# The second half's new cell moved ahead of the first half's full h in a step of an LSTM on VectorE

## The chip, the cores and the metric

The kernel runs on one core of one Trainium2 chip, in one launch. The metric is device microseconds of that core, from the start to the end of the program. One profiled execution gives the trace; its own time stands beside its span below.

## What is computed

The input x is (8, 1024, 512). Two layers follow each other, each added to its input. The first is a mixer without recurrence over time: two 512 by 512 matrices with a Gelu between them and a rank-8 correction for each of the 8 samples, made from a conditioning vector. The second is an LSTM over 1,024 steps of time, with a state of 8 by 512:

```python
def step(carry, xz_t):
    prev_h, prev_c = carry
    z = xz_t + prev_h @ Wh
    ai, af, ao, ag = jnp.split(z, 4, axis=1)
    i = jax.nn.sigmoid(ai)
    f = jax.nn.sigmoid(af)
    o = jax.nn.sigmoid(ao)
    g = jnp.tanh(ag)
    next_c = f * prev_c + i * g
    next_h = o * jnp.tanh(next_c)
    return ((next_h, next_c), next_h)
```

Step t+1 needs next_h of step t, so the 1,024 steps form one serial chain.

## The kernel before

A first block loads the weights, builds the low-rank factors and splits Wh into two halves of 16 bits, `wh_hi` and `wh_lo`. The second block is the main one, and the change lies in it. All work is ordered by hand: each engine has its own program, and waits on semaphores (`wait_ge`) tie the programs together. An engine takes its instructions in the order written, so a wait holds everything behind it.

Time is cut into 32 blocks (`NBLK`) of 32 steps (`TB`). TensorE runs a loop of 8 turns over 4 blocks, VectorE and ScalarE a loop of 16 turns over 2 blocks.

The 512 channels of a step are cut into two halves of 256, called `half` 0 and 1. Each half goes through this chain, once in a step:

1. `recur` (TensorE, L773) multiplies h by Wh into `z_bank[half]`. h is held as two 16-bit parts in `h_st`, a high and a low one. Four matmuls, one for each 32-row strip, make one group; each step has 16 such groups.
2. `to_lanes` (VectorE, L930) transposes the bank into `zt`; `sum_parts` (L936) adds the two parts into `z`.
3. `gates` (ScalarE, L845) takes tanh of all gates into `gt`; `out_gate` (L850) scales the output gate into `os`.
4. `cell_parts` (VectorE, L942) makes f*c and i*g into `parts`; `new_cell` (L949) adds them into the cell, which lies in `gt`.
5. `cell_tanh` (ScalarE, L856) takes tanh of the cell into `tc`.
6. `h_high` (VectorE, L957) writes os*tc, rounded to 16 bits, into `h_st`. `h_full` (L964) writes the same product in 32 bits into `hs`, which is a part of `arena`. `h_rest` (L972) takes the high part from the full value and writes what is left as the low part into `h_st`; its end raises `h_ok[half]`, for which TensorE waits.

`h_rest` waits for the end of the `h_full` of its half (`h32_ok`), `new_cell` for the end of the `cell_parts` of its half (`parts_ok`), and `h_high` for `cell_tanh` (`tc_ok`). `h_full` of half 0 also waits for a seed that ScalarE writes long before (`seed_ok`), and computes that wait's value in VectorE's sequencer.

ScalarE has its own fixed order in a step (L873 to L880): gates of half 0, the next seed of half 0, output gate 0, gates 1, cell tanh 0, the next seed of half 1, output gate 1, cell tanh 1.

TensorE has this order in a step (L807 to L816): first two matmuls of the next projection (`project`, L762) and three terms of the mixer of a later block (`mix`, L689 to L739), which need no state of this step. Then

```python
pe.wait_ge(h_ok[0], t + 1)
recur(s % 4, 0, (0, 1))
pe.wait_ge(seed_ok[1], t + 1)
recur(s % 4, 1, (0,))
pe.wait_ge(h_ok[1], t + 1)
recur(s % 4, 0, (2, 3), stop=True).then_inc(z_ps[0], 1)
recur(s % 4, 1, (1,))
recur(s % 4, 1, (2, 3), stop=True).then_inc(z_ps[1], 1)
```

So the low part of half 0 opens six groups, that of half 1 the next ten, and the fourth of these ten ends the bank for which `to_lanes(0)` waits.

VectorE's own step stands at L1014 to L1029, with the jobs for other blocks (taking a projection, L924; turning x and y; the mixer's products) ahead of `to_lanes(0)`. The functions that the diff touches follow with their line numbers.

Of the kernel before, what the change touches and what calls it, by code (L numbers as in the profile page):

```python
# [24 lines left out]
def lowrank_mixer_then_lstm(nc, x, cond, base_up, base_down, ln_gamma, ln_beta, W1, bias1,  # L25
# [36 lines left out]
    with ExitStack() as ctx:  # L62
# [530 lines left out]
        with nc.Block() as block:  # L593
# [289 lines left out]
            def _(dve):  # L883
                def turn_x(m, B, buf, nth):

                    if B == 0:
                        dve.wait_ge(ld_x[buf], 16 * KC * nth)
                        if not isinstance(m, int) or m > 1:
                            dve.wait_ge(x2_ok, m * KC - KC)
                    nc.vector.transpose(xT[buf][:, B, :].rearrange("p (b t) -> p b t", b=NB),  # L890
                                        xn[:, buf].rearrange("p b (r B) -> p B b r", B=KC)[:, B]).then_inc(xT_ok, 1)

                def turn_y(n, i):
                    dve.wait_ge(y_scaled, n * KC + (i + 1))
                    if i % 2 == 0:
                        dve.wait_ge(y_free[i // 2], n + 1)
                    nc.vector.transpose(y_n[i // 2][:, 2 * P * (i % 2):2 * P * (i % 2 + 1)].rearrange("p (b r c) -> p b c r", b=2, c=KC),
                                        y_t.rearrange("p (b c t) -> p b c t", b=2, c=KC)).then_inc(y_ok, 1)

                def mix(m, buf, s):  # L900
                    if s == UM_AT + 1:
                        dve.wait_ge(um_ps, m + 1)
                        nc.vector.tensor_tensor(um, mix_out(4)[:, 0:TOK].rearrange("p (b t) -> p b t", t=TB), own[:],
                                                ALU.mult).then_inc(um_ok, 1)
                    if s == VM_AT + 1:
                        dve.wait_ge(vm_ps, m + 1)
                        nc.vector.tensor_tensor(vm, mix_out(9)[:, 0:TOK].rearrange("p (b t) -> p b t", t=TB), own[:],
                                                ALU.mult).then_inc(vm_ok, 1)
                    for B in range(KC):
                        if s == X2_AT[B]:  # L910

                            dve.wait_ge(out_ps, m * KC + (B + 1))
                            nc.vector.scalar_tensor_tensor(  # L913
                                out=x2s[:, bass.ds((m & (XS - 1)) * KC + B, 1), :].rearrange("p a (t b) -> p (a b) t", b=NB),
                                in0=xT[buf][:, B, :].rearrange("p (b t) -> p b t", b=NB), scalar=2.0 * H_SCALE,
                                in1=mix_out(10 + B)[:, 0:TOK].rearrange("p (b t) -> p b t", b=NB), op0=ALU.mult,
                                op1=ALU.add).then_inc(x2_ok, 1)

                def take_projection(u, buf, q, sent):

                    dve.wait_ge(proj_ps, u + 1)
                    if sent is not None:
                        dve.wait_ge(ld_seed[buf], 16 * KC * sent)
                    nc.vector.scalar_tensor_tensor(  # L924
                        out=xz_ev[buf], in0=proj_bank[buf][:], scalar=w_scale[:, 0:1],
                        in1=bias_r[:, D * q:D * (q + 1)], op0=ALU.mult, op1=ALU.add).then_inc(ev_ok, 1)

                def to_lanes(half, t):
                    dve.wait_ge(z_ps[half], t + 1)
                    nc.vector.transpose(zt[half][:].rearrange("p a b -> p (a b)"),  # L930
                                        z_bank[half][:, 0:256]).then_inc(zt_ok[half], 1)

                def sum_parts(half, turn, t):
                    dve.wait_ge(zt_ok[half], t + 1)
                    low = (turn + 1) % 4
                    nc.vector.tensor_tensor(z[half][:], zt[half][:, :, NB * turn:NB * (turn + 1)],  # L936
                                            zt[half][:, :, NB * low:NB * (low + 1)], ALU.add).then_inc(z_ok[half], 1)

                def cell_parts(half, t):

                    dve.wait_ge(gt_ok[half], t + 1)
                    nc.vector.scalar_tensor_tensor(out=parts[half][:], in0=gt[half][:, 0:4, :], scalar=1.0,  # L942
                                                   in1=gt[half][:, 6:10, :], op0=ALU.add,
                                                   op1=ALU.mult).then_inc(parts_ok[half], 1)

                def new_cell(half, t):

                    dve.wait_ge(parts_ok[half], t + 1)
                    nc.vector.scalar_tensor_tensor(out=cell2[half], in0=parts[half][:, 2:4, :], scalar=0.5,  # L949
                                                   in1=parts[half][:, 0:2, :], op0=ALU.mult,  # L950
                                                   op1=ALU.add).then_inc(cell_ok[half], 1)

                def h_high(half, turn, t):

                    ch = slice(2 * half, 2 * half + 2)
                    dve.wait_ge(tc_ok[half], t + 1)
                    nc.vector.tensor_tensor(h_st[:, turn, ch, NB * turn:NB * (turn + 1)], os_[half][:], tc[half][:], ALU.mult)  # L957

                def h_full(half, pos, t):

                    ch = slice(2 * half, 2 * half + 2)
                    if half == 0:
                        dve.wait_ge(seed_ok[half], t + 2)
                    nc.vector.tensor_tensor(hs[:, pos, ch, :], os_[half][:], tc[half][:],  # L964
                                            ALU.mult).then_inc(h32_ok[half], 1)

                def h_rest(half, pos, turn, t):

                    ch = slice(2 * half, 2 * half + 2)
                    low = (turn + 1) % 4  # L970
                    dve.wait_ge(h32_ok[half], t + 1)
                    nc.vector.tensor_tensor(h_st[:, turn, ch, NB * low:NB * (low + 1)], hs[:, pos, ch, :],  # L972
                                            h_st[:, turn, ch, NB * turn:NB * (turn + 1)],
                                            ALU.subtract).then_inc(h_ok[half], 1)
# [27 lines left out]
                with nc.Fori(0, NBLK // 2, engines=[mybir.EngineType.DVE], hint_back_edge=True) as r:  # L1002
                    for blk in range(2):
                        n = 2 * r + blk
                        for s in range(TB):
                            t = n * TB + s
                            pos = blk * TB + s
                            if s in TURN_X_AT:
                                turn_x(n + 3, TURN_X_AT.index(s), 1 - blk, r + (2 + blk))
                            if s % KC == 0:  # L1010
                                ahead = KC + s // KC
                                take_projection(n * (2 * KC) + ahead, ahead & 1, ahead % KC, n * KC + ahead // 2)
                            mix(n + 2, blk, s)
                            if s % YT == YT - 2:  # L1014
                                turn_y(n, s // YT)
                            to_lanes(0, t)
                            sum_parts(0, s % 4, t)
                            to_lanes(1, t)
                            cell_parts(0, t)
                            sum_parts(1, s % 4, t)  # L1020
                            new_cell(0, t)
                            cell_parts(1, t)
                            h_high(0, (s + 1) % 4, t)
                            h_full(0, pos, t)
                            new_cell(1, t)
                            h_rest(0, pos, (s + 1) % 4, t)
                            h_high(1, (s + 1) % 4, t)
                            h_full(1, pos, t)
                            h_rest(1, pos, (s + 1) % 4, t)  # L1029
# [29 lines left out]
```

## Time and profile before

| what | value |
|---|---|
| median of the runs | 3997.61 us (2 runs, 3994.57 to 4000.65) |
| the profiled execution's own time | 3997.18 us |
| its span, first to last instruction | 3995.4 us |
| mean granted TensorE clock | 0.994 |
| TensorE matmul busy | 3879.4 us, 97% of the span |
| TensorE weight load busy | 2750.1 us, 69% |
| VectorE busy | 3037.7 us, 76% |
| ScalarE busy | 1746.4 us, 44% |
| GpSimd busy | 275.7 us, 7% |

PE is TensorE's matmul, PEld its weight load, DVE VectorE, ACT ScalarE, POOL GpSimd, SP SyncE. A busy share is the time in which at least one instruction of the engine ran; the ends of matmuls are modelled, so a busy PE need not be one at its limit. VectorE and ScalarE start an instruction before the one ahead of it has ended, so their rows overlap.

### The profile page before, as it was taken

How to read it: one execution, taken by the hardware profiler on the slowest of the kernel's cores; microseconds unless marked ns; L12 is line 12 of the kernel's file. 1: busy time of each engine (PE TensorE's matmuls, PEld its weight loads, DVE VectorE, ACT ScalarE, POOL GpSimd, SP SyncE). 2: the span in 40 equal slices, each digit the busy share in tenths (PEclk: the TensorE clock that was granted, in tenths of full speed). 3: DMA queues.
4: the chain of work that ended last, by engine and by line, in shares of the span. 5: the costliest groups of instructions: out<-in, count | busy, mean ns of one | idle time of the engine just before them, and what ended most of it. 6: DMA issues, size and time to landing. Idle time of an engine off the chain costs nothing.

```text
span 3995.4 us, 183445 instructions
## 1 busy us (share of the span) xinstructions
PE 3879.4 (97%) x74808; PEld 2750.1 (69%) x74808; DVE 3037.7 (76%) x15234; ACT 1746.4 (44%) x8337; POOL 275.7 (7%) x287
## 2 busy tenths in 40 slices
PE   6799999999999999999999999999999999999998
PEld 2577776777777777677777777677777777767775
DVE  6377777777777777777777777777777777777776
ACT  0044444444444444444444444444444444444443
POOL 1000000000000000000000000000000000000001
PEclk9999999999999999999999999999999999999999
DMA  9311111111111111111111111111111111111111
GB/s 384 112 29 30 31 29 30 28 28 32 32 30 29 27 31 30 31 31 29 32 26 27 32 32 29 30 27 32 29 31 30 29 32 27 27 31 32 30 30 27
DMA packets 141990, 162.50 MB, mean 41 GB/s; under 512 B 26296, under 2 KB 96952, under 8 KB 140000
## 3 DMA queue, kind: packets, MB, share of 16 engines
q1 hardware_dynamic: 137808, 145.37, 13.5%
q8 instruction: 597, 9.78, 1.0%
q0 software_dynamic: 608, 4.26, 0.3%
q14 instruction: 241, 1.97, 0.2%
q10 hardware_dynamic: 2736, 1.12, 0.1%
HBM read 65.13 MB, written 17.30 MB: 21 GB/s over the span
## 4 chain that ended last, share of the span: by engine, by line
PE 81%; DVE 7%; ACT 6%; issue 2%; POOL 0%; DVEq 0%; ACTq 0%; DMA 0%; SPq 0%; POOLq 0%
PE bank L773 44%; PE bank L762 22%; PE bank L734 6%; PE bank L703 5%; ACT bank L831 3%; DVE zt L930 2%; ACT gt L845 2%; PE bank L739 2%; PE bank L708 1%; DVE z L936 1%; DVE arena L924 1%; ACT os L850 1%; DVE arena L964 1%; DVE parts L942 1%; DVE h_st L972 1%
## 5 line engine op out<-in xcount | busy, mean ns | idle before, releaser
L773 PE MATMUL bank<-wh_hi,h_st 128*32 128x256 f16 x32768 | 1866.4, 274 | 32.7 <-DVE h_st L972 15.9
L773 PE MATMUL bank<-wh_lo,h_st 128*32 128x256 f16 x32768 | 1856.4, 273 | 6.0 <-issue 6.0
L845 ACT ACTIVATE gt<-z 128x64 f32<-128x64 f32 x2048 | 512.0, 250 | 2043.5 <-DVE z L936 2043.5
L762 PE MATMUL bank<-wx_m,arena 128*128 128x512 f32 x2088 | 1169.7, 644 | 0.7 <-DVE arena L913 0.7
L930 DVE STREAM_TRANSPOSE zt<-bank 128x256 f32<-128x256 f32 x2048 | 920.9, 450 | 328.1 <-PE bank L773 316.4
L773 PEld LDWEIGHTS bank<-wh_hi,h_st 128*32 128x32 f16 x32768 | 870.8, 96 | 319.3 <-DVE h_st L972 221.8
L831 ACT ACTIVATE bank<-arena,turn_mask 128x256 f32<-128x256 f32 x2050 | 943.0, 460 | 30.4 <-DVE arena L998 30.4
L773 PEld LDWEIGHTS bank<-wh_lo,h_st 128*32 128x32 f16 x32768 | 879.1, 97 | 13.2
L942 DVE SCALAR_TENSOR_TENSOR parts<-gt 128x32 f32<-128x32 f32 x2048 | 392.8, 192 | 243.8 <-ACT gt L845 243.8
L936 DVE TENSOR_TENSOR z<-zt 128x64 f32<-128x64 f32 x2048 | 463.0, 226 | 35.2
L957 DVE TENSOR_TENSOR h_st<-os,tc 128x16 f16<-128x16 f32 x2048 | 356.1, 174 | 159.8 <-ACT tc L856 159.8
L762 PEld LDWEIGHTS bank<-wx_m,arena 128*128 128x128 f32 x2088 | 312.0, 188 | 226.2 <-issue 225.3
L856 ACT ACTIVATE tc<-gt 128x16 f32<-128x16 f32 x2048 | 424.3, 207 | 3.8 <-DVE gt L949 3.8
L703 PEld LDWEIGHTS bank<-arena,based 128*128 128x128 f32 x2176 | 310.3, 192 | 159.1 <-issue 159.1
L734 PEld LDWEIGHTS bank<-arena,baseu 128*128 128x128 f32 x2176 | 309.7, 191 | 158.9 <-issue 158.9
L850 ACT ACTIVATE os<-gt 128x16 f32<-128x16 f32 x2048 | 407.2, 199 | 0.0
L972 DVE TENSOR_TENSOR h_st<-arena,h_st 128x16 f16<-128x16 f32 x2048 | 357.6, 175 | 37.7 <-issue 2.8
L653 POOL TENSOR_TENSOR arena<-arena 128x256 f32 (+1 forms) x132 | 147.7, 1119 | 3345.9 <-DVE arena L964 3343.6
L964 DVE TENSOR_TENSOR arena<-os,tc 128x16 f32<-128x16 f32 x2048 | 351.8, 172 | 0.0
L949 DVE SCALAR_TENSOR_TENSOR gt<-parts 128x16 f32<-128x16 f32 x2048 | 343.2, 168 | 3.6 <-issue 3.6
L703 PE MATMUL bank<-arena,based 128*128 128x128 f32 x2176 | 332.5, 277 | 0.0
L734 PE MATMUL bank<-arena,baseu 128*128 128x128 f32 x2176 | 331.9, 276 | 0.0
(102 smaller groups left out, 1440.8 us busy)
## 6 DMA issues: line engine op xcount, KB each, us to landing
arena<-arena SPq DMA_DIRECT2D x1040, 64.0 KB, 2.0
arena<-in_L_cond_W_dram SPq DMA_DIRECT2D x16, 2048.0 KB, 13.5
arena<-in_x_dram SPq DMA_DIRECT2D x144, 128.0 KB, 3.2
out_dram<-arena SPq DMA_DIRECT2D x264, 64.0 KB, 1.7
arena<-in_L_cond_Wh_dram SPq DMA_DIRECT2D x4, 1024.0 KB, 16.5
arena<-in_L_cond_Wx_dram POOLq DMA_DIRECT2D x4, 1024.0 KB, 13.5
arena<-in_L_cond_b_dram ACTq DMA_DIRECT2D x1, 1024.0 KB, 5.4
arena<-in_L_cond_W_dram SPq DMA_DIRECT2D x1, 1024.0 KB, 9.2
```

The lines of the kernel that those rows point to most:

```text
L703: nc.tensor.matmul(mix_out(5 + lc)[:, tokens], based[:, term, lc * P:(lc + 1) * P], xT[buf][:, term, tokens], start=(term == 0), stop=False)
L734: nc.tensor.matmul(mix_out(10 + B)[:, tokens], baseu[:, term, B * P:(B + 1) * P], midT[:, term, tokens], start=(term == 0), stop=False)
L762: mm = nc.tensor.matmul(proj_bank[buf][:], tokens, wx_m[:, kb, D * q:D * (q + 1)], start=(kb == 0), stop=(kb == KC - 1))
L773: mm = nc.tensor.matmul(z_bank[n_half][32 * q:32 * q + 4 * NB, 0:256], h_st[:, parity, kb, :], wh_v[part][:, kb, :, q, 64 * n_half:64 * n_ ...
L831: nc.scalar.activation(z_bank[half][:, 0:256], seeds[:, s // 4 % 8, half, :], ACT.Identity, scale=turn_mask[:, s % 4:s % 4 + 1]).then_inc( ...
L845: nc.scalar.activation(gt[half][:, 0:8, :], z[half][:], ACT.Tanh, scale=gate_s).then_inc(gt_ok[half], 1)
L850: nc.scalar.activation(os_[half][:], gt[half][:, 4:6, :], ACT.Copy, bias=0.5 * H_SCALE, scale=0.5 * H_SCALE)
L856: nc.scalar.activation(tc[half][:], cell2[half], ACT.Tanh, scale=0.5).then_inc(tc_ok[half], 1)
L930: nc.vector.transpose(zt[half][:].rearrange("p a b -> p (a b)"), z_bank[half][:, 0:256]).then_inc(zt_ok[half], 1)
L936: nc.vector.tensor_tensor(z[half][:], zt[half][:, :, NB * turn:NB * (turn + 1)], zt[half][:, :, NB * low:NB * (low + 1)], ALU.add).then_in ...
L942: nc.vector.scalar_tensor_tensor(out=parts[half][:], in0=gt[half][:, 0:4, :], scalar=1.0, in1=gt[half][:, 6:10, :], op0=ALU.add, op1=ALU.m ...
L972: nc.vector.tensor_tensor(h_st[:, turn, ch, NB * low:NB * (low + 1)], hs[:, pos, ch, :], h_st[:, turn, ch, NB * turn:NB * (turn + 1)], ALU ...
```

## The change

VectorE's call of `new_cell(1, t)` moves up by one place, from behind `h_full(0, pos, t)` to ahead of it. No instruction is added or removed, no operand changes, and the other engines' programs stay as they are.

```diff
                             new_cell(0, t)
                             cell_parts(1, t)
                             h_high(0, (s + 1) % 4, t)
+                            new_cell(1, t)
                             h_full(0, pos, t)
-                            new_cell(1, t)
                             h_rest(0, pos, (s + 1) % 4, t)
                             h_high(1, (s + 1) % 4, t)
                             h_full(1, pos, t)
```

## Rows read from the trace of the kernel before

**Rows 1.** The page: the chain that ended last, share of the span by engine.
```profile
PE 81%; DVE 7%; ACT 6%; issue 2%; POOL 0%; DVEq 0%; ACTq 0%; DMA 0%; SPq 0%; POOLq 0%
```

**Rows 2.** The waits: engine, line, waited-for: us in total, times, longest us.
```profile
PEld bank L773 <- DVE h_st L972: 221.8, 959, 1.1
```

**Rows 3.** One line's instructions: L773, the weight loads, first and last start.
```profile
L773 PEld LDWEIGHTS bank<-wh_hi,h_st x32768: 92/97/97, 205.1 to 3977.4; 128*32 128x32 f16 x200
```

**Rows 4.** VectorE in one step, by time: start us, us, instruction, [idle before].
```profile
2003.19 0.19 DVE L942 SCALAR_TENSOR_TENSOR parts<-gt 128x32 f32<-128x32 f32 x1 [0.24 <-ACT gt L845]
2003.30 0.17 DVE L957 TENSOR_TENSOR h_st<-os,tc 128x16 f16<-128x16 f32 x1
2003.39 0.18 DVE L964 TENSOR_TENSOR arena<-os,tc 128x16 f32<-128x16 f32 x1
2003.49 0.17 DVE L949 SCALAR_TENSOR_TENSOR gt<-parts 128x16 f32<-128x16 f32 x1
2003.61 0.17 DVE L972 TENSOR_TENSOR h_st<-arena,h_st 128x16 f16<-128x16 f32 x1
2003.93 0.18 DVE L957 TENSOR_TENSOR h_st<-os,tc 128x16 f16<-128x16 f32 x1 [0.16 <-ACT tc L856]
2004.03 0.17 DVE L964 TENSOR_TENSOR arena<-os,tc 128x16 f32<-128x16 f32 x1
2004.23 0.17 DVE L972 TENSOR_TENSOR h_st<-arena,h_st 128x16 f16<-128x16 f32 x1
```

**Rows 5.** TensorE in the same step, by time: two weight loads, then matmuls.
```profile
2003.83 0.10 PEld L773 LDWEIGHTS bank<-wh_hi,h_st 128*32 128x32 f16 x4 [0.20 <-DVE h_st L972]
...
2004.46 0.10 PEld L773 LDWEIGHTS bank<-wh_hi,h_st 128*32 128x32 f16 x4
...
2003.00 0.83 PE L703 MATMUL bank<-arena,based 128*128 128x128 f32 x6
...
2004.39 0.28 PE L773 MATMUL bank<-wh_lo,h_st 128*32 128x256 f16 x4
2004.50 0.28 PE L773 MATMUL bank<-wh_hi,h_st 128*32 128x256 f16 x4
```

**Rows 6.** Steps with other TensorE work ahead: a block's first and its eighteenth.
```profile
561.92 0.17 DVE L972 TENSOR_TENSOR h_st<-arena,h_st 128x16 f16<-128x16 f32 x1
...
562.15 0.10 PEld L773 LDWEIGHTS bank<-wh_hi,h_st 128*32 128x32 f16 x4 [0.33 <-DVE h_st L972]
...
1450.73 0.17 DVE L972 TENSOR_TENSOR h_st<-arena,h_st 128x16 f16<-128x16 f32 x1
...
1451.00 0.10 PEld L773 LDWEIGHTS bank<-wh_hi,h_st 128*32 128x32 f16 x4
```

**Rows 7.** Groups by line, VectorE: xcount, busy us, mean ns, idle before, releasers.
```profile
L942 DVE SCALAR_TENSOR_TENSOR parts<-gt 128x32 f32<-128x32 f32 x2048 | 392.8, 192 | 243.8 <-ACT gt L845 243.8
L972 DVE TENSOR_TENSOR h_st<-arena,h_st 128x16 f16<-128x16 f32 x2048 | 357.6, 175 | 37.7 <-issue 2.8
```

**Rows 8.** VectorE in the next step, by time.
```profile
2006.85 0.19 DVE L942 SCALAR_TENSOR_TENSOR parts<-gt 128x32 f32<-128x32 f32 x1 [0.24 <-ACT gt L845]
...
2007.26 0.17 DVE L972 TENSOR_TENSOR h_st<-arena,h_st 128x16 f16<-128x16 f32 x1
```

**Rows 9.** ScalarE in the first step, by time: output gates, gates and cell tanh.
```profile
2002.81 0.20 ACT L850 ACTIVATE os<-gt 128x16 f32<-128x16 f32 x1
2002.91 0.24 ACT L845 ACTIVATE gt<-z 128x64 f32<-128x64 f32 x1
...
2003.57 0.20 ACT L850 ACTIVATE os<-gt 128x16 f32<-128x16 f32 x1
2003.69 0.21 ACT L856 ACTIVATE tc<-gt 128x16 f32<-128x16 f32 x1
```

**Rows 10.** VectorE where its loop turns back, by time.
```profile
441.63 0.75 DVE L924 SCALAR_TENSOR_TENSOR arena<-bank,w_scale,bias_r 128x512 f32<-128x512 f32 x1 [0.82 <-issue]
```

## The prediction
> **What bounds the kernel now.** I read the chain of waits first, then the table of waits, then one step by time, engine by engine. The chain puts 81% of the span on TensorE [rows 1]. Taken alone, that says that TensorE sets the time and that a move on VectorE is free. The table of waits says otherwise: 959 times TensorE's weight load sat idle until `h_rest` on VectorE, 221.8 us in all [rows 2]. There are 1,024 steps, so in 959 of the 1,023 passages from one step to the next TensorE is waiting for h, and in the other 64 it is not.
>
> The step by time shows which h. `h_rest` of half 0 starts at 2003.61 and lasts 0.17, so it ends at 2003.78 [rows 4]; the first weight load on h starts at 2003.83, after 0.20 of idle time [rows 5]. That is 0.05 behind the end. In a block's first step TensorE had been idle longer, 0.33, and the load still comes 0.06 behind the end (561.92 + 0.17, then 562.15) [rows 6]. The distance to the end of `h_rest` stays and the idle time varies, so the `h_rest` is the releaser. In the block's eighteenth step the load comes 0.10 behind the end (1450.73 + 0.17, then 1451.00) and no idle time stands on it [rows 6]: there TensorE's own queue is later, by some 0.045.
>
> Once released, TensorE runs six groups for the first half of h, 0.11 apart, the sixth at 2004.39; the seventh needs `h_rest` of half 1 and starts at 2004.50, again 0.11 later [rows 5]. Its weights are loaded at 2004.46, later than the usual place one group ahead, but the row of matmuls has no hole. So half 1 is just in time, and half 0 sets the step: parts 1, `h_full` 0, `h_rest` 0, sixteen groups, transpose, gates, and round again. A mean step is (3977.4 - 205.1) / 1,023 = 3.69 us [rows 3].
>
> **The change, part by part.** Nothing is added or removed; five calls of VectorE matter, four of which change neighbours. I take three measures from the rows.
>
> First, the pitch of short instructions that do not wait for each other: `h_high` 0, `h_full` 0 and `new_cell` 1 start at 2003.30, 2003.39 and 2003.49, so 0.095 apart, although each lasts 0.17 [rows 4].
>
> Second, the distance where one needs the other's end: in half 1 `h_full` starts at 2004.03 and `h_rest` at 2004.23, 0.20 apart with nothing between [rows 4]. The idle time ahead of `h_rest` is 37.7 - 2.8 = 34.9 us in all, which over the 1,024 second halves is 0.034 from the end of the one to the start of the other [rows 7].
>
> Third, the same distance in half 0: 2003.39 to 2003.61, 0.22, with `new_cell` 1 between [rows 4]. So before the change `new_cell` 1 lies in the gap that `h_rest` 0 has to wait through anyway. Its price now is about nothing.
>
> Moved ahead of `h_full` 0 it leaves that gap empty and takes a slot on the way to `h_rest` 0. The new times, in the step of [rows 4]: `h_high` 0 stays at 2003.30, since it waits for ScalarE. `new_cell` 1 could start 0.095 later, at 2003.395, but needs the end of `cell_parts` 1, which now lies only two places ahead: 2003.19 + 0.192 (its mean [rows 7]) + 0.034 = 2003.416. `h_full` 0, queued behind that wait, follows a pitch later, at 2003.511, in place of 2003.39. `h_rest` 0 follows 0.206 later (0.172 and 0.034), at 2003.717, in place of 2003.61: 0.107 late. The next step gives 2006.85 + 0.192 + 0.034 + 0.095 + 0.206 = 2007.377 in place of 2007.26, 0.117 late [rows 7, 8]. I take 0.112. What is queued behind is nothing else until `h_high` 1, which waits for ScalarE until 2003.93 and so has room.
>
> No row shows `new_cell` 1 in its new place, so I bound it. From below: the wait for `cell_parts` costs nothing and `h_rest` takes the 0.20 of half 1: 2003.30 + 0.095 + 0.095 + 0.20 = 2003.69, 0.08 late. From above: `h_full` follows `new_cell` by the 0.12 that lies between `new_cell` 1 and `h_rest` 0 now (2003.49 to 2003.61), and `h_rest` follows by 0.22: 2003.416 + 0.12 + 0.22 = 2003.756, 0.146 late. A gain is excluded here: `h_full` 0 cannot start earlier with one more instruction ahead of it. The value taken is nearest to the pitch and the release of short rows of the same form.
>
> What is won on the other side: `new_cell` 1 ends 0.07 sooner. ScalarE's `cell_tanh` 1 starts at 2003.69, behind the output gate at 2003.57; the pitch behind an output gate is 0.10 (2002.81 to 2002.91), so it can start at 2003.67 and no sooner [rows 9]. Half 1 gains 0.02 and was not what TensorE's matmuls were held by, so I count it as nothing. With the first group 0.11 later, its weights will find it waiting no more.
>
> Two kinds of passage pay less. In the 64 where TensorE's queue was 0.045 behind, the loss is 0.067. In the 15 where VectorE's loop turns back, VectorE sat 0.82 idle ahead of the next projection's take-over and then needed 0.75 for it [rows 10], so `to_lanes` 0 is late for VectorE's sake, and a TensorE 0.11 later costs nothing. The sum: 944 x 0.112 = 105.7, 64 x 0.067 = 4.3, 15 x 0, together 110.0 us. The profiled execution took 3997.18, 0.4 from the median of the runs; the forecast is 4107.
>
> A rule of the Trainium skill speaks against this cost. VectorE: DVE Perf Modes, section "The DRAIN you can't avoid", says that the next operation does not start until the pipeline is empty, and that a semaphore between operations costs nothing extra; its section on two instructions with no wait between them lets an operation that isn't held start sooner. Taken by the first sentence, order is free and the time stays. The rows above decide against it here, with 0.095 where there is no dependence and 0.20 where there is one.
>
> **The rivals.** *The order of four is free.* If VectorE ran its short instructions strictly one behind the other, the four from `h_high` 0 to `h_rest` 0 would end at the same time in either order: 3997. For it: four instructions of 0.17 in both orders. Against it: they overlap, by 0.08, wherever no wait stands [rows 4].
>
> *TensorE's own queue sets the start of the groups.* The chain's 81% speaks for it, and the mixer's matmuls, 2003.00 + 0.83, end just where the groups start [rows 1, 5]. Then `h_rest` 0 may come later until its end passes that end by more than 0.05, and the time stays or gains what half 1 gains: 1,023 x 0.02 = 20 us, so 3977; not slower. It decides if those ends are real and the 0.107 fits under them. Against it: the fixed 0.05 to 0.06 behind `h_rest` in steps with different work ahead [rows 5, 6], and a matmul's end is modelled. It needs more than 0.05 of slack in nearly all steps, and only 64 show any.
>
> *Half 1 sets the step.* If the late weights at 2004.46 hold the matmuls back, and ScalarE follows `new_cell` 1 by the whole 0.07, 1,023 x 0.07 = 72 us are won: 3925. Against it: no hole at 2004.50 [rows 5].
>
> *The wait costs nothing.* The 0.08 of the lower bound: 944 x 0.08 + 64 x 0.035 = 77.8, so 4075, just under the 2% line.
>
> **How the numbers follow.** The forecast, slower by more than 2%, has 0.87; the order being free 0.04; TensorE's queue 0.04; the wait at nothing 0.03; half 1 setting the step 0.02. The range goes from the lower bound, 4075, to the upper, 944 x 0.146 + 64 x 0.101 = 144.3, so 4142. The 2% line, about what a measurement of this kernel can tell from no change, lies at 4077.6 above and 3917.7 below. Slower is the forecast's 0.87. Within 2% are the order, the queue, the wait and half of the half-1 case, whose 3925 lies 1.8% below: 0.12. Faster is the other half of that case, 0.01.
>
> **What would show it.** In the changed profile `new_cell` 1 starts some 0.12 behind `h_high` 0, `h_full` 0 another 0.095 and `h_rest` 0 another 0.21 behind that, with nothing between the last two. TensorE's idle time ahead of the first load on h grows from 0.20 to about 0.31 and is still put down to `h_rest`; the seventh group's weights load one group ahead again; ScalarE's `cell_tanh` 1 moves by 0.02 at most. The mean step grows by about 0.108. The prediction is wrong if `h_rest` 0 keeps its distance to `cell_parts` 1, or if it moves and TensorE's first load does not.

## The result and the profile after

The changed kernel takes 4112.62 us (2 runs, 4112.25 to 4113.0) beside 3997.61: a ratio of 1.029, 95% interval 1.0265 to 1.0315. The profiled execution took 4112.25, 115.1 more than that of before. 4107 was predicted.

The page after, its span, busy times and the chain that ended last by engine:

```profile
span 4110.2 us, 183445 instructions
...
PE 3883.7 (94%) x74808; PEld 2814.2 (68%) x74808; DVE 3130.3 (76%) x15234; ACT 1718.4 (42%) x8337; POOL 276.4 (7%) x287
...
PE 38%; DVE 32%; ACT 21%; issue 6%; POOL 0%; ACTq 0%; DVEq 0%; POOLq 0%
```

The instructions are as many as before, and TensorE does the same work; what grew is waiting. The chain that gave TensorE 81% [rows 1] now gives it 38%. Yet TensorE waited for the same `h_rest` before and after; only the wait is 0.12 longer. So the 81% was no evidence that TensorE set the time.

The table of waits (engine, line, waited-for: us in total, times, longest), and the first and last recurrent weight load of the run:

```profile
PEld bank L773 <- DVE h_st L972: 349.8, 1023, 1.0
```

```profile
L773 PEld LDWEIGHTS bank<-wh_hi,h_st x32768: 92/97/97, 200.8 to 4092.2; 128*32 128x32 f16 x200
```

The 959 waits of [rows 2] are now 1,023, every passage from one step to the next, and the idle time grew by 128.0 us. From first to last load the run takes 3891.4 us, where [rows 3] give 3772.3: 119.1 more, 0.116 a passage. The work ahead of the first step happened to end 4.3 sooner; the rest is the 115 measured.

One step of VectorE, by time (start us, us, instruction):

```profile
2067.20 0.19 DVE L942 SCALAR_TENSOR_TENSOR parts<-gt 128x32 f32<-128x32 f32 x1 [0.24 <-ACT gt L845]
2067.31 0.17 DVE L957 TENSOR_TENSOR h_st<-os,tc 128x16 f16<-128x16 f32 x1
2067.43 0.17 DVE L949 SCALAR_TENSOR_TENSOR gt<-parts 128x16 f32<-128x16 f32 x1
2067.53 0.18 DVE L964 TENSOR_TENSOR arena<-os,tc 128x16 f32<-128x16 f32 x1
2067.74 0.17 DVE L972 TENSOR_TENSOR h_st<-arena,h_st 128x16 f16<-128x16 f32 x1
2067.92 0.17 DVE L957 TENSOR_TENSOR h_st<-os,tc 128x16 f16<-128x16 f32 x1
2068.01 0.17 DVE L964 TENSOR_TENSOR arena<-os,tc 128x16 f32<-128x16 f32 x1
2068.21 0.17 DVE L972 TENSOR_TENSOR h_st<-arena,h_st 128x16 f16<-128x16 f32 x1
```

Count from `cell_parts` 1. `h_high` 0 still comes 0.11 behind it. `new_cell` 1 follows at 0.23, held until `cell_parts` 1 has ended, `h_full` 0 at 0.33 in place of 0.20, and `h_rest` 0 at 0.54 in place of 0.42 [rows 4]. The 0.21 between the last two is now empty. Half 1 lost nothing: its `h_rest` stands at 1.01, 0.03 sooner than before.

TensorE's weight loads in the same step, the first and the seventh group's:

```profile
2067.96 0.10 PEld L773 LDWEIGHTS bank<-wh_hi,h_st 128*32 128x32 f16 x4 [0.32 <-DVE h_st L972]
...
2068.52 0.11 PEld L773 LDWEIGHTS bank<-wh_hi,h_st 128*32 128x32 f16 x4
```

The first load comes 0.05 behind the end of `h_rest` 0, as in [rows 5], after 0.32 of idle time in place of 0.20. The seventh loads 0.56 behind the first, where it had been late at 0.63: half 1 is no longer near the path.

ScalarE, the output gate and the cell tanh of half 1:

```profile
2067.58 0.20 ACT L850 ACTIVATE os<-gt 128x16 f32<-128x16 f32 x1
2067.68 0.20 ACT L856 ACTIVATE tc<-gt 128x16 f32<-128x16 f32 x1
```

They are 0.10 apart, so `cell_tanh` 1 is held by ScalarE's own queue, and `new_cell` 1 won it 0.02 of its 0.07 [rows 9].

### The profile page after: what moved, and what is told of

It is laid out like the page before. It is cut to its first block, busy times and chain, and to the rows that moved or that the text cites. A ratio compares the mean times of both kernels' runs of the same rounds, so it can differ in the third digit from the quotient of the medians.

```text
span 4110.2 us, 183445 instructions
## 1 busy us (share of the span) xinstructions
PE 3883.7 (94%) x74808; PEld 2814.2 (68%) x74808; DVE 3130.3 (76%) x15234; ACT 1718.4 (42%) x8337; POOL 276.4 (7%) x287
## 4 chain that ended last, share of the span: by engine, by line
PE 38%; DVE 32%; ACT 21%; issue 6%; POOL 0%; ACTq 0%; DVEq 0%; POOLq 0%
PE bank L773 33%; DVE zt L930 11%; ACT gt L845 9%; ACT bank L831 9%; DVE z L936 6%; DVE parts L942 5%; DVE arena L964 4%; DVE h_st L972 4%; ACT os L850 3%; DVE h_st L957 2%; PE bank L762 2%; PE bank L703 1%; PE bank L734 1%; PE bank L689 0%; PE bank L720 0%
## 5 line engine op out<-in xcount | busy, mean ns | idle before, releaser
L773 PE MATMUL bank<-wh_hi,h_st 128*32 128x256 f16 x32768 | 1866.2, 274 | 148.5 <-DVE h_st L972 50.9
L773 PE MATMUL bank<-wh_lo,h_st 128*32 128x256 f16 x32768 | 1856.2, 273 | 5.1 <-issue 5.1
L773 PEld LDWEIGHTS bank<-wh_hi,h_st 128*32 128x32 f16 x32768 | 875.3, 96 | 372.7 <-DVE h_st L972 349.8
L773 PEld LDWEIGHTS bank<-wh_lo,h_st 128*32 128x32 f16 x32768 | 879.1, 97 | 15.4
L856 ACT ACTIVATE tc<-gt 128x16 f32<-128x16 f32 x2048 | 411.9, 201 | 0.0
L964 DVE TENSOR_TENSOR arena<-os,tc 128x16 f32<-128x16 f32 x2048 | 352.7, 172 | 4.6 <-issue 4.6
## 6 DMA issues: line engine op xcount, KB each, us to landing
arena<-in_x_dram SPq DMA_DIRECT2D x144, 128.0 KB, 3.2
```

What stands on the lines that cost most here:

```text
L773: mm = nc.tensor.matmul(z_bank[n_half][32 * q:32 * q + 4 * NB, 0:256], h_st[:, parity, kb, :], wh_v[part][:, kb, :, q, 64 * n_half:64 * n_ ...
```

## The experiments

The table gives, for every kernel, the median time of its runs; the ratio to the kernel before on the same chip with its 95% interval; the median step, from the start of one `cell_parts` 0 to that of the next over the 1,023 passages of its trace; and the median distance from the start of `cell_parts` 1 to that of `h_rest` 0. Medians leave out the few steps with special work, so they show the edit by itself. Beside the kernels from the third row on, the kernel before took 3994.65 to 3995.89, so the ratios, and not the times, are what to compare between rows.

| kernel | us | ratio (interval) | step, us | `h_rest` 0 behind `cell_parts` 1 |
|---|---|---|---|---|
| before | 3997.61 | 1 | 3.658 | 0.413 |
| changed | 4112.62 | 1.0290 (1.0265 to 1.0315) | 3.780 | 0.535 |
| cell ahead of `h_high` 0 | 4179.45 | 1.0462 (1.0445 to 1.0480) | 3.851 | 0.606 |
| filler in the slot | 4079.78 | 1.0212 (1.0195 to 1.0229) | 3.733 | 0.487 |
| filler in the slot, with the wait | 4130.63 | 1.0338 (1.0322 to 1.0354) | 3.779 | 0.536 |
| changed, filler in the gap | 4122.37 | 1.0322 (1.0305 to 1.0340) | 3.778 | 0.535 |
| cell behind `h_rest` 0 | 4181.33 | 1.0468 (1.0450 to 1.0485) | 3.845 | 0.414 |
| changed, seed 1 last | 4109.39 | 1.0284 (1.0267 to 1.0301) | 3.778 | 0.535 |
| before, seed 1 last | 4046.06 | 1.0125 (1.0108 to 1.0142) | 3.713 | 0.414 |
| before, seed's wait at `cell_parts` 1 | 4065.66 | 1.0177 (1.0163 to 1.0191) | 3.710 | 0.397 |
| changed, seed's wait at `cell_parts` 1 | 4182.04 | 1.0463 (1.0449 to 1.0478) | 3.834 | 0.521 |
| before, seed counted apart | 3976.68 | 0.9954 (0.9940 to 0.9967) | 3.646 | 0.401 |
| changed, seed counted apart | 4089.56 | 1.0239 (1.0225 to 1.0253) | 3.767 | 0.523 |

**Cell ahead of `h_high` 0.**

```diff
+                            new_cell(1, t)
                             h_high(0, (s + 1) % 4, t)
                             h_full(0, pos, t)
-                            new_cell(1, t)
                             h_rest(0, pos, (s + 1) % 4, t)
```

> new_cell 1 stands ahead of h_high 0, the rest as before. Theory (each place on the way to h_rest 0 costs its pitch, and the wait for cell_parts 1 costs what it holds): new_cell 1 starts as in the changed kernel, some 0.23 behind cell_parts 1, h_high 0 comes 0.10 behind it in place of 0.11 behind cell_parts 1, and h_rest 0 lands some 0.21 late; 4200 to 4215 us, with cell_tanh 1 where the changed kernel has it. Rival (all that counts is that the gap ahead of h_rest 0 stands empty): as the changed kernel, 4112. Rival (the order of the four is free): 3998.

It took 4179.45. Both rivals are out, but the size was off: `h_rest` 0 is 0.193 late, not 0.21. VectorE in one step:

```profile
1540.71 0.19 DVE L942 SCALAR_TENSOR_TENSOR parts<-gt 128x32 f32<-128x32 f32 x1 [0.24 <-ACT gt L845]
1540.94 0.18 DVE L949 SCALAR_TENSOR_TENSOR gt<-parts 128x16 f32<-128x16 f32 x1
1541.03 0.17 DVE L957 TENSOR_TENSOR h_st<-os,tc 128x16 f16<-128x16 f32 x1
1541.12 0.17 DVE L964 TENSOR_TENSOR arena<-os,tc 128x16 f32<-128x16 f32 x1
1541.32 0.17 DVE L972 TENSOR_TENSOR h_st<-arena,h_st 128x16 f16<-128x16 f32 x1
```

`new_cell` 1 starts 0.23 behind `cell_parts` 1, as in the changed kernel, and now `h_high` 0 is behind that hold as well. But `h_full` 0 follows `h_high` 0 after 0.085 (median), not 0.095. That difference is taken up again below.

**A filler in the slot.** A product that nobody reads goes into `spare`, in the place that the change gives to `new_cell` 1.

```diff
+                def filler():
+                    nc.vector.tensor_tensor(spare[:], os_[0][:], tc[0][:], ALU.mult)
...
                             h_high(0, (s + 1) % 4, t)
+                            filler()
                             h_full(0, pos, t)
                             new_cell(1, t)
```

> A product of 16 columns that nobody reads stands where the change puts new_cell 1; it waits for nothing. new_cell 1 stays where it was before. Theory (pitch and hold add up, 0.095 to 0.10 and 0.02): only the pitch is paid, h_rest 0 lands 0.09 to 0.10 late, 4085 to 4097 us, 15 to 27 below the changed kernel; new_cell 1 comes 0.10 later than before and cell_tanh 1 with it, which must not matter. Rival (it is the wait for cell_parts 1 that costs): near 3998. Rival (half 1 sets the step as well): cell_tanh 1 later by 0.10 adds to it, over 4130.

It took 4079.78, a little under the range. VectorE in one step:

```profile
1508.38 0.19 DVE L943 SCALAR_TENSOR_TENSOR parts<-gt 128x32 f32<-128x32 f32 x1 [0.23 <-ACT gt L846]
1508.49 0.17 DVE L958 TENSOR_TENSOR h_st<-os,tc 128x16 f16<-128x16 f32 x1
1508.58 0.17 DVE L979 TENSOR_TENSOR spare<-os,tc 128x16 f32<-128x16 f32 x1
1508.66 0.17 DVE L965 TENSOR_TENSOR arena<-os,tc 128x16 f32<-128x16 f32 x1
1508.75 0.17 DVE L950 SCALAR_TENSOR_TENSOR gt<-parts 128x16 f32<-128x16 f32 x1
1508.86 0.17 DVE L973 TENSOR_TENSOR h_st<-arena,h_st 128x16 f16<-128x16 f32 x1
```

From `h_high` 0 to `new_cell` 1 the starts lie 0.26 apart over three pitches. The slot alone makes `h_rest` 0 0.074 late, 60% of the change's 0.122. `new_cell` 1, 0.07 later than before, delays half 1, and the step still grows by 0.075 only.

**The same filler with the wait.**

```diff
-                def filler():
+                def filler(t):
+                    dve.wait_ge(parts_ok[1], t + 1)
                     nc.vector.tensor_tensor(spare[:], os_[0][:], tc[0][:], ALU.mult)
```

> The filler of the second experiment, in the same place, now also waits for cell_parts 1, as new_cell 1 does; it still reads nothing of it. Theory (the part that the second experiment lacked is the hold for cell_parts 1, and neither the form of new_cell nor what it reads): h_full 0 starts 0.22 behind h_high 0 and h_rest 0 0.12 late in place of 0.07, per step as the changed kernel; 4112 to 4128 us with the pauses that the longer loop body showed. Rival (new_cell 1 costs more for its form): as the second experiment, 4075 to 4085.

It took 4130.63, 3 us over the range, and `h_rest` 0 stands at 0.536, within 0.001 of the changed kernel's place. So the other 40%, 0.048, is what the hold for `cell_parts` 1 costs, with all that it delays behind it; neither the form of `new_cell` nor the data that it reads costs anything. The 18 us over the changed kernel do not lie in the ordinary step, whose median is the same within 0.001; the next experiment meets them too.

**The changed kernel with a filler in the gap.**

```diff
                             new_cell(1, t)
                             h_full(0, pos, t)
+                            filler()
                             h_rest(0, pos, (s + 1) % 4, t)
```

> The changed kernel with a product of 16 columns that nobody reads put between h_full 0 and h_rest 0. Theory (that gap is empty since the change and holds one short instruction for nothing): 4108 to 4117 us, h_rest 0 still 0.21 behind h_full 0. Rival (each instruction more on VectorE costs its pitch wherever it stands): 0.095 a step more, some 4205.

It took 4122.37: 5 us over the range, far under the rival's 4205. VectorE, from `h_full` 0 to `h_rest` 0 in one step, and then this kernel's table of waits, where VectorE waited for nothing that the profile shows:

```profile
1521.64 0.18 DVE L965 TENSOR_TENSOR arena<-os,tc 128x16 f32<-128x16 f32 x1
1521.73 0.17 DVE L979 TENSOR_TENSOR spare<-os,tc 128x16 f32<-128x16 f32 x1
1521.85 0.17 DVE L973 TENSOR_TENSOR h_st<-arena,h_st 128x16 f16<-128x16 f32 x1
```

```profile
DVE spare L979 <- issue: 7.6, 32, 0.3
DVE arena L965 <- issue: 4.6, 16, 0.3
```

The filler fits into the 0.21 that `h_rest` 0 waits through, and the ordinary step is no longer than the changed kernel's (3.778, 3.780). That is the place in which `new_cell` 1 stood before the change, and why it was free there. What is over lies at a few fixed places of the loop body, which pause in each of its 16 turns: of the two shown, the changed kernel has the second alone (4.6 us, at its L964). Apart from the loop's turn, and counted in VectorE's instructions from the loop's branch, its sequencer's included, the pauses of this kernel stand at the 86th, 214th, 598th, 726th and 1,110th. In all thirteen kernels they stand at counts of this row, 128 or a multiple of it apart (the 470th and 982nd are the others). So a pause stays at its count, and an edit decides which instruction stands there; one more in each step makes the body longer, 1,135 in place of 1,071, so that it reaches one count more. Why the pauses stand at these counts is open.

**Cell behind `h_rest` 0.** The move the other way.

```diff
                             h_full(0, pos, t)
-                            new_cell(1, t)
                             h_rest(0, pos, (s + 1) % 4, t)
+                            new_cell(1, t)
```

> new_cell 1 moves the other way, behind h_rest 0; the rest as before. Theory (half 1 was just in time): h_rest 0 stays where it was before, new_cell 1 and cell_tanh 1 come 0.20 later, the seventh group waits for h_rest 1, and the step grows by that less the little room that it had, 0.14 to 0.20: 4140 to 4200 us, with TensorE's first load on h where it was. Rival (half 1 has room to spare, so only half 0 counts): 3990 to 4005.

It took 4181.33, as expected. TensorE's weight loads in one step, the sixth and the seventh group's, and the table of waits:

```profile
1539.74 0.11 PEld L773 LDWEIGHTS bank<-wh_lo,h_st 128*32 128x32 f16 x4
...
1540.13 0.10 PEld L773 LDWEIGHTS bank<-wh_hi,h_st 128*32 128x32 f16 x4 [0.28 <-DVE h_st L972]
```

```profile
PEld bank L773 <- DVE h_st L972: 507.8, 1975, 1.1
```

Half 0 is where it was (0.414), and yet TensorE stops twice in a step: 1,975 waits, the second of them at the seventh group. `h_rest` 1 came 0.214 later (medians from `cell_parts` 0: 1.696 and 1.910), and the step grew by 0.187. So half 1 had some 0.03 of room. The old place of `new_cell` 1 was the only one of the four tried that neither half pays for.

**Seed of half 1 last, in the changed kernel and in the kernel before.** On ScalarE:

```diff
-                            next_seed(1, t, s)
                             out_gate(1, t)
                             cell_tanh(1, t)
+                            next_seed(1, t, s)
```

> The changed kernel, and ScalarE takes the output gate 1 and cell tanh 1 ahead of the seed of half 1, so that cell tanh 1 can follow new_cell 1 at once. Theory (half 0 sets the step, half 1 has room): cell_tanh 1 and h_rest 1 start some 0.05 to 0.07 sooner than in the changed kernel as far as VectorE's own order lets them, and the time stays, 4107 to 4120 us. Rival (the change failed because ScalarE's order withheld what half 1 won): 4040 to 4070.

It took 4109.39 in the changed kernel. ScalarE, output gate 1 and cell tanh 1:

```profile
1516.26 0.22 ACT L850 ACTIVATE os<-gt 128x16 f32<-128x16 f32 x1
1516.69 0.22 ACT L856 ACTIVATE tc<-gt 128x16 f32<-128x16 f32 x1 [0.22 <-DVE gt L949]
```

Now `cell_tanh` 1 waits for `new_cell` 1 alone and starts 0.047 sooner than in the changed kernel (median), `h_rest` 1 0.033 sooner, and the step stays, 3.778. What half 1 won is given to half 1, where nobody waits for it.

> The same reordering on ScalarE alone, in the kernel before. Theory: cell_tanh 1 was held by new_cell 1 and not by the seed, so it stays within 0.02 of its place; the seed of half 1 ends some 0.6 later, about when the fifth group needs it; 3990 to 4015 us. Rival (the seed is needed sooner than that): the fifth group waits, over 4030. Rival (half 1 sets the step): under 3985.

In the kernel before it took 4046.06, and the first rival has it: the seed is needed sooner than I had thought. The recurrent line's own list of what TensorE sat idle for has a new entry:

```profile
  ACT bank L831: 76.3, 499
```

`cell_tanh` 1 stayed within 0.002 of its place, as the theory has it, but the fifth group now waits for the seed, by 0.044 (its matmuls start at 1.790 behind `cell_parts` 0 in place of 1.746, medians). I had put the seed's end at about the time of need, and there it is, at 1.738. What I had left out is the distance from a release to TensorE's start: the fifth group starts 0.052 behind the seed's end, much as the first starts 0.05 behind that of `h_rest` 0.

**The seed's wait moved to `cell_parts` 1**, in both kernels. `h_full` 0 waits for t + 2, all else in the step for t + 1, and that sum is an instruction in VectorE's sequencer between `h_high` 0 and `h_full` 0. In the kernel before (duration min/median/max in ns, first and last start):

```profile
L963 DVEq ALU_OP  x1024: 40/40/58, 208.2 to 3979.1; - x171
```

`h_full` 0 starts 0.044 behind the end of that sum (median) in the kernel before, in the changed kernel and with the waiting filler. With the filler that waits for nothing, and with the cell ahead of `h_high` 0, it starts 0.122 behind it: there the sum is done while `h_full` 0 still waits for its turn.

```diff
+                    if half == 1:
+                        dve.wait_ge(seed_ok[0], t + 2)
                     dve.wait_ge(gt_ok[half], t + 1)
                     nc.vector.scalar_tensor_tensor(out=parts[half][:], in0=gt[half][:, 0:4, :], scalar=1.0,
...
-                    if half == 0:
-                        dve.wait_ge(seed_ok[half], t + 2)
```

> The kernel before, with the wait for the seed of half 0 and the sum that makes its value moved from h_full 0 to cell_parts 1, which sits idle for ScalarE anyway. Theory (that sum in VectorE's sequencer is what makes h_full 0 come 0.095 behind h_high 0, where the filler without one came 0.088 behind, and last 175 ns in place of 169): h_rest 0 starts 0.007 to 0.013 sooner in each step, 3982 to 3990 us beside some 3996. Rival (the 0.095 is the pitch behind any instruction that waited): no change, within 3 us.

> The same move of the seed's wait in the changed kernel. Theory: h_full 0 comes 0.092 behind new_cell 1 in place of 0.099, and h_rest 0 0.007 to 0.013 sooner; 4097 to 4105 us. Rival (the pitch behind an instruction that waited is what it is): 4109 to 4115.

They took 4065.66 and 4182.04: both far slower, which neither theory had. VectorE in the kernel before with this edit, `cell_parts` 1 to `h_full` 0:

```profile
1500.57 0.19 DVE L944 SCALAR_TENSOR_TENSOR parts<-gt 128x32 f32<-128x32 f32 x1 [0.31 <-ACT gt L845]
1500.68 0.17 DVE L959 TENSOR_TENSOR h_st<-os,tc 128x16 f16<-128x16 f32 x1
1500.77 0.17 DVE L964 TENSOR_TENSOR arena<-os,tc 128x16 f32<-128x16 f32 x1
```

The path behind `cell_parts` 1 did become shorter, 0.397 in place of 0.413 (0.521 in place of 0.535 in the changed one). But `cell_parts` 1 now has two waits, and it starts 0.07 later behind ScalarE's gates, 0.31 idle in place of 0.24: the trace has a separate wait instruction at the line of the gates' wait, ahead of it, in each step (that line's instructions: duration min/median/max in ns, first and last start):

```profile
L943 DVEq EVENT_SEMAPHORE  x1024: 21/21/21, 205.2 to 4046.9; - x171
```

The moved sum is not what costs: it ends 0.44 ahead of `cell_parts` 1. From the end of the gates to `cell_parts` 1 it is 0.102 in place of 0.033 (medians): 0.036 to the wait instruction, its 0.021, and 0.045 behind it. The edit put its own price on the path. The ordinary step's 0.052 makes 53 of the 70 us; the rest goes with the pauses, two of which stand at `cell_parts` 1 in this longer body.

**The first seed counted apart**, in both kernels: the same sum leaves the path without a second wait. `h_full` 0 now waits for the same number as the rest of the step, and the trace has the sum at the line of the wait ahead of `to_lanes` (L929) in 992 steps.

```diff
-        z_init = sem("z_init")
+        z_init, first_seed = sem("z_init"), sem("first_seed")
...
-                pe.wait_ge(seed_ok[0], 1)
+                pe.wait_ge(first_seed, 1)
...
-                def seed(half, t, s):
+                def seed(half, t, s, told=None):
...
-                                         scale=turn_mask[:, s % 4:s % 4 + 1]).then_inc(seed_ok[half], 1)
+                                         scale=turn_mask[:, s % 4:s % 4 + 1]).then_inc(told or seed_ok[half], 1)
...
-                    seed(half, 0, 0)
+                    seed(half, 0, 0, first_seed if half == 0 else None)
...
-                        dve.wait_ge(seed_ok[half], t + 2)
+                        dve.wait_ge(seed_ok[half], t + 1)
```

> The kernel before, in which the first seed of half 0 is counted on a semaphore of its own, so that h_full 0 waits for the same number as the rest of the step and the sum in VectorE's sequencer leaves the place between h_high 0 and h_full 0; nothing is put elsewhere on the path. Theory (that sum costs some 0.010 there and makes h_full 0 some 7 ns longer, as the two kernels with the wait moved showed 0.085 and 168 ns): h_rest 0 starts 0.012 to 0.018 sooner in each step with cell_parts 1 where it was; 3976 to 3986 us beside some 3996. Rival (TensorE or half 1 takes the step over): 3990 to 4000.

> The same edit in the changed kernel. Theory: h_full 0 0.092 or less behind new_cell 1 in place of 0.099, h_rest 0 0.012 to 0.018 sooner, 4094 to 4104 us; so the loss of the change stays at 0.12 a step with or without that sum. Rival (the sum makes up a part of the change's loss): the gain here is over twice that in the kernel before, under 4090.

The kernel before with this edit takes 3976.68, in the theory's range and 0.46% under the kernel before (interval 0.9940 to 0.9967), and so beats both kernels of this study. VectorE in one step, and where it waited for nothing shown:

```profile
1469.31 0.19 DVE L942 SCALAR_TENSOR_TENSOR parts<-gt 128x32 f32<-128x32 f32 x1 [0.24 <-ACT gt L845]
1469.42 0.17 DVE L957 TENSOR_TENSOR h_st<-os,tc 128x16 f16<-128x16 f32 x1
1469.51 0.17 DVE L964 TENSOR_TENSOR arena<-os,tc 128x16 f32<-128x16 f32 x1
1469.59 0.17 DVE L949 SCALAR_TENSOR_TENSOR gt<-parts 128x16 f32<-128x16 f32 x1
1469.71 0.18 DVE L972 TENSOR_TENSOR h_st<-arena,h_st 128x16 f16<-128x16 f32 x1
```

```profile
DVE arena L890 <- issue: 6.5, 16, 0.4
```

`cell_parts` 1 is where it was, and `h_rest` 0 comes 0.012 sooner (median). The step is 0.012 shorter, which over 1,023 passages makes 12 of the 18 us. The rest goes with the pauses: the kernel before has 2.8 us of them at `h_rest` [rows 7] and 3.6 at `new_cell` in its table of waits, this one none there and 6.5 at a turn of x (L890), a job that lies in TensorE's time. Passage by passage in the two traces, those that had the two pauses are 8.0 us shorter in all than the 0.012 accounts for, and those behind the new one 3.0 us longer. So the move of the pauses makes 5 of the other 6.

The changed kernel takes 4089.56, below the theory's range and just under the rival's line; but its gain, some 20 us by the two ratios (1.0290 and 1.0239), is not twice the other's 18, and the step gains 0.013 beside 0.012. It remains 113 us behind its twin. So the loss of the change does not hang on that sum.

## Why the prediction held, and where it was off

**What bounds.** `h_rest` 0 releases TensorE in each step: the distance of 0.05 from its end to the first load stayed in the changed kernel, and all 1,023 passages wait for it. The 64 that waited for TensorE's own queue before wait for VectorE now, and lost 0.076 each where 0.067 was put. The rival of TensorE's queue is out.

**The move.** The prediction split 0.112 into a pitch of 0.095 and a hold of 0.021, less a few thousandths for the place of `h_rest`. The sum was near, 0.122 measured, but the split failed: the two fillers show 0.074 for the slot and 0.048 for the hold. The 0.095 came from `h_high` 0 to `h_full` 0 [rows 4], a pair with the sequencer's sum between them; without it the pitch is 0.085 to 0.088. And the hold costs more than its own 0.03, since `h_full` 0 follows a held instruction after 0.10 (median 0.099) in place of 0.085 behind the filler that waits for nothing. A part of that is the sequencer's sum again: it starts 0.014 behind the held `new_cell` 1, so the hold delays it too, while the filler that waits for nothing hides it. With the sum off the path, `h_full` 0 follows `new_cell` 1 after 0.093, and the change still makes `h_rest` 0 0.122 late (0.401 and 0.523). So the 0.122 does not hang on the sum; the split that the two fillers show does in part. The two errors had opposite signs; that the prediction came nearer in its sum than in its terms is luck.

**The gap.** That `new_cell` 1 was free in its old place and that the gap would stand empty is shown by the filler in the gap.

**Half 1.** Its gain was put at nothing, and it is nothing: with ScalarE's order out of the way it gets ahead and the step stays. That it was just in time is shown by the move the other way.

**The sum.** 119.1 us from first to last load beside 110.0 predicted. By kinds of passage, the 944 ordinary ones lost 114.5 where 105.7 was put (0.121 each in place of 0.112), the 64 lost 4.9 where 4.3 was put, and the 15 at the loop's turn won 0.3 where nothing was put. So the missing 9 are the ordinary passage, by which the move was undersized; the earlier start took 4.3 back.

**Order is free.** The Trainium skill's VectorE: DVE Perf Modes, section "The DRAIN you can't avoid", would make the order of the four indifferent by its sentence that the next operation does not start until the pipeline is empty, taken alone. The runs here do not bear that reading out: `h_full` 0 starts 0.10 behind a `new_cell` 1 that lasts 0.17, and the three orders tried with `h_rest` 0 last of the four differ by up to 185 us. What fits them is the rule of Perfetto Trace Analysis, section "DVE / Act Engine Instruction", of the Trainium skill: an instruction's shown end is the acknowledged write, and the semaphore's news has to travel after that. The trace agrees, with 0.034 from the end of `h_full` to the start of `h_rest`.

## What to carry to other kernels

Where VectorE had to wait for its own last result it had a gap, 0.21 from start to start here, and an instruction that stood in it was free; moved out, it cost a slot (0.074) and what it waits for itself (0.048). Before moving work earlier, look for which of two chains the next engine waits; what the other chain wins is lost. Read the waits beside the chain: an engine with 97% busy and 81% of the chain was being held in 959 of 1,023 steps by 0.2 us each.

## What the runs showed of the hardware that was not expected

- A sum in VectorE's sequencer between two short instructions, the first of which had waited, cost about 0.01 us: the pitch was 0.095 with it and 0.088 without. The instruction behind it starts 0.044 after its end. In the kernel before, taking it out of the path was worth 0.012 a step.
- A second wait on one VectorE instruction, for a seed that had ended 0.29 us ahead of the gates, cost 0.07 us: the trace has a separate wait instruction ahead of it that holds until the gates have ended, and the instruction starts 0.045 behind that.
- VectorE pauses at a few places of the loop body in each turn, by 0.2 to 0.4 us, and in all thirteen kernels these lie 128 instructions or a multiple of it apart (at some of the 86th, 214th, 470th, 598th, 726th, 982nd and 1,110th from the loop's branch). An edit decides which instruction stands there, and the cost hangs on that: two pauses on the way to `h_rest` 0 (2.8 and 3.6 us) gave back 8.0 us when they went, and one at a turn of x (6.5 us) cost 3.0.
